# Gate and up of the expert FFNs turned: weights as the loaded operand, copied to a fixed place by VectorE

### What does this kernel compute?

```python
def _L0_ffn_ref(x, router_w, gate_up_w, down_w, ...):   # 16 experts, TOP_K = 2
    top_vals, top_idx = jax.lax.top_k(jnp.einsum('btc,ec->bte', x, router_w), TOP_K)
    gates = jax.nn.sigmoid(top_vals)
    w_full = zeros.at[arange(N)[:, None], sel].add(gw)
    gu = jnp.einsum('nc,ech->neh', xf, gate_up_w)        # 128 -> 2 * 128 per expert
    gate, up = jnp.split(gu, 2, axis=-1)
    h = jax.nn.silu(gate) * up
    out_all = jnp.einsum('neh,ehc->nec', h, down_w)      # 128 -> 128
    moe = jnp.einsum('ne,nec->nc', w_full, out_all)
    shared = silu(x @ shared_gate_w.T) * (x @ shared_up_w.T) @ shared_down_w.T
    return moe + shared

x = x + 0.5 * _L0_ffn_ref(_layernorm(x), ...)
x = x + _L0_attn_ref(_layernorm(x), ...)
x = x + 0.5 * _L0_ffn_ref(_layernorm(x), ...)
```

### What does the change do?

In both expert FFNs the operands of gate and up change places: the weights become the loaded operand and the turned rows the moving one, so gate and up come out with the hidden values on the partitions, ready for the down product. The second transposes, their two PSUM banks, and VectorE's copy of them go, and with them one step of the pipeline (down follows for pair i-2). VectorE copies the gate and up weights of each tile (128 x 256) from SBUF to one of two fixed places in SBUF, a pair ahead, after two register loads of its own. The first transposes get two PSUM banks instead of one. Each tile has now two gate/up products of 128 columns instead of one of 256.

The diff of the first FFN:

```diff
--- before.py
+++ after.py
@@ -763,22 +763,21 @@
     with Scope(nc, tag) as s, nc.Block(no_gpsimd_drain=True) as block:
         rows = [s.sb(f"rows{k}", [P, 2, D]) for k in range(ring)]
         rows_t = [s.sb(f"rows_t{k}", [P, 2 * P]) for k in range(2)]
-        gate = [s.sb(f"gate{k}", [P, 2, FFN_HID]) for k in range(2)]
-        hid = [s.sb(f"hid{k}", [P, 2, FFN_HID]) for k in range(2)]
-        hid_t = [s.sb(f"hid_t{k}", [P, 2 * P]) for k in range(2)]
+        gate = [s.sb(f"gate{k}", [FFN_HID, 2 * P]) for k in range(2)]
+        hid_t = [s.sb(f"hid_t{k}", [FFN_HID, 2 * P]) for k in range(2)]
+        fixed = [s.sb(f"fixed{k}", [P, 2, 2 * FFN_HID]) for k in range(2)]
+        fixed_ready = s.sem("fixed_ready")
         out = [s.sb(f"out{k}", [P, 2, D]) for k in range(2)]
-        t_ps, down_ps = s.ps("t_ps"), s.ps("down_ps")
-        gu_ps = [s.ps(f"gu_ps{k}", [P, 2, 2 * FFN_HID]) for k in range(2)]
-        ht_ps = [s.ps(f"ht_ps{k}") for k in range(2)]
+        t_ps, down_ps = [s.ps(f"t_ps{k}") for k in range(2)], s.ps("down_ps")
+        gu_ps = [s.ps(f"gu_ps{k}", [FFN_HID, 2, 2 * P]) for k in range(2)]
         out_ps = [s.ps(f"out_ps{k}") for k in range(2)]
         arrived = [s.sem(f"arrived{k}") for k in range(ring)]
         stored = [s.sem(f"stored{k}") for k in range(2)]
         turned, turn_copied, gu_done, silu_done, hid_ready = (
             s.sem(n) for n in ("turned", "turn_copied", "gu_done", "silu_done", "hid_ready"))
-        hid_turned, hid_copied, out_done, out_copied = (
-            s.sem(n) for n in ("hid_turned", "hid_copied", "out_done", "out_copied"))
+        out_done, out_copied = (s.sem(n) for n in ("out_done", "out_copied"))
         shared_ready, shared_done, x_updated = s.sem("shared_ready"), s.sem("shared_done"), s.sem("x_updated")
-        units = SharedUnits(s, *shared, banks=(ht_ps, out_ps)) if shared else None
+        units = SharedUnits(s, *shared, banks=((s.ps("unit_ps"), down_ps), out_ps)) if shared else None
         stores = core.ffn_out_rows.rearrange("(a p) d -> p a d", p=P)
 
         @block.gpsimd
@@ -800,14 +799,14 @@
             for n in range(RANK_UNITS, UNITS if shared else 0):
                 units.product(nc, pe, core, n, RANK_UNITS)
             pe.wait_ge(core.experts_loaded, 16 * 2)
-            for i in range(PAIRS + 3):
+            for i in range(PAIRS + 2):
 
                 if i < PAIRS:
                     pe.wait_ge(arrived[i % ring], 32 * (i // ring) + 16 * width(i))
-                    if i >= 1:
-                        pe.wait_ge(turn_copied, i)
+                    if i >= 2:
+                        pe.wait_ge(turn_copied, i - 1)
                     for h in range(width(i)):
-                        last = nc.tensor.transpose(t_ps[:, h * P:(h + 1) * P], rows[i % ring][:, h, :], core.c("ident"))
+                        last = nc.tensor.transpose(t_ps[i % 2][:, h * P:(h + 1) * P], rows[i % ring][:, h, :], core.c("ident"))
                     last.then_inc(turned, 1)
 
 
@@ -817,9 +816,12 @@
                         expert[2 * q + h] = pe.value_load(
                             core.expert_ids[0:1, 2 * q + h:2 * q + h + 1], min_val=0, max_val=FFN_EXPERTS - 1)
                     pe.wait_ge(turn_copied, q + 1)
+                    pe.wait_ge(fixed_ready, q + 1)
                     for h in range(width(q)):
-                        last = nc.tensor.matmul(gu_ps[q % 2][:, h, :], rows_t[q % 2][:, h * P:(h + 1) * P],
-                                                core.gate_up[:, expert[2 * q + h], :], start=True, stop=True)
+                        for g in range(2):
+                            last = nc.tensor.matmul(gu_ps[q % 2][:, g, h * P:(h + 1) * P],
+                                                    fixed[q % 2][:, h, g * FFN_HID:(g + 1) * FFN_HID],
+                                                    rows_t[q % 2][:, h * P:(h + 1) * P], start=True, stop=True)
                     last.then_inc(gu_done, 1)
 
                 q = i - 2
@@ -827,13 +829,6 @@
                     pe.wait_ge(hid_ready, q + 1)
                     if shared and q == 0:
                         pe.wait_ge(units.kept, UNITS - RANK_UNITS)
-                    for h in range(width(q)):
-                        last = nc.tensor.transpose(ht_ps[q % 2][:, h * P:(h + 1) * P], hid[q % 2][:, h, :], core.c("ident"))
-                    last.then_inc(hid_turned, 1)
-
-                q = i - 3
-                if 0 <= q < PAIRS:
-                    pe.wait_ge(hid_copied, q + 1)
                     if q >= 2:
                         pe.wait_ge(out_copied, q - 1)
                     for h in range(width(q)):
@@ -852,21 +847,21 @@
         def _(act):
             for n in range(RANK_UNITS, UNITS if shared else 0):
                 units.keep(nc, act, n, RANK_UNITS)
-            for i in range(PAIRS + 3):
+            for i in range(PAIRS + 2):
                 if i < PAIRS:
                     act.wait_ge(turned, i + 1)
                     if i >= 2:
 
                         act.wait_ge(gu_done, i - 1)
-                    nc.scalar.activation(rows_t[i % 2][:, 0:width(i) * P], t_ps[:, 0:width(i) * P], ACT.Copy).then_inc(turn_copied, 1)
+                    nc.scalar.activation(rows_t[i % 2][:, 0:width(i) * P], t_ps[i % 2][:, 0:width(i) * P], ACT.Copy).then_inc(turn_copied, 1)
                 q = i - 1
                 if 0 <= q < PAIRS:
                     act.wait_ge(gu_done, q + 1)
                     if q >= 2:
 
                         act.wait_ge(hid_ready, q - 1)
-                    nc.scalar.activation(gate[q % 2][:, 0:width(q), :], gu_ps[q % 2][:, 0:width(q), 0:FFN_HID], ACT.Silu).then_inc(silu_done, 1)
-                q = i - 3
+                    nc.scalar.activation(gate[q % 2][:, 0:width(q) * P], gu_ps[q % 2][:, 0, 0:width(q) * P], ACT.Silu).then_inc(silu_done, 1)
+                q = i - 2
                 if 0 <= q < PAIRS:
                     act.wait_ge(out_done, q + 1)
                     if q >= 2:
@@ -877,22 +872,29 @@
 
         @block.vector
         def _(vec):
+            def fix_weights(i):
+
+                mine = [vec.value_load(core.expert_ids[0:1, 2 * i + h:2 * i + h + 1], min_val=0, max_val=FFN_EXPERTS - 1)
+                        for h in range(width(i))]
+                if i >= 2:
+                    vec.wait_ge(gu_done, i - 1)
+                for h in range(width(i)):
+                    last = nc.vector.tensor_copy(fixed[i % 2][:, h, :], core.gate_up[:, mine[h], :])
+                last.then_inc(fixed_ready, 1)
+
+            vec.wait_ge(core.experts_loaded, 16 * 2)
+            fix_weights(0)
             for i in range(PAIRS + 2):
                 q = i - 1
                 if 0 <= q < PAIRS:
                     vec.wait_ge(silu_done, q + 1)
                     if q >= 2:
 
-                        vec.wait_ge(hid_turned, q - 1)
-                    nc.vector.tensor_tensor(hid[q % 2][:, 0:width(q), :], gate[q % 2][:, 0:width(q), :],
-                                            gu_ps[q % 2][:, 0:width(q), FFN_HID:], ALU.mult).then_inc(hid_ready, 1)
-                q = i - 2
-                if 0 <= q < PAIRS:
-                    vec.wait_ge(hid_turned, q + 1)
-                    if q >= 2:
-
                         vec.wait_ge(out_done, q - 1)
-                    nc.vector.tensor_copy(hid_t[q % 2][:, 0:width(q) * P], ht_ps[q % 2][:, 0:width(q) * P]).then_inc(hid_copied, 1)
+                    nc.vector.tensor_tensor(hid_t[q % 2][:, 0:width(q) * P], gate[q % 2][:, 0:width(q) * P],
+                                            gu_ps[q % 2][:, 1, 0:width(q) * P], ALU.mult).then_inc(hid_ready, 1)
+                if i + 1 < PAIRS:
+                    fix_weights(i + 1)
 
                 if shared and i % 4 == 1 and i // 4 < SEQ_TILES:
                     if i == 1:
```

The last FFN has the same edits; of its diff, VectorE's part:

```diff
...
@@ -1973,15 +1971,26 @@
 
         @block.vector
         def _(vec):
+            def fix_weights(i):
+
+                mine = [vec.value_load(core.expert_ids[0:1, 2 * i + h:2 * i + h + 1], min_val=0, max_val=FFN_EXPERTS - 1)
+                        for h in range(width(i))]
+                if i >= 2:
+                    vec.wait_ge(gu_done, i - 1)
+                for h in range(width(i)):
+                    last = nc.vector.tensor_copy(fixed[i % 2][:, h, :], core.gate_up[:, mine[h], :])
+                last.then_inc(fixed_ready, 1)
+
+            fix_weights(0)
             for i in range(PAIRS + 2):
                 q = i - 1
                 if 0 <= q < PAIRS:
                     vec.wait_ge(silu_done, q + 1)
                     if q >= 2:
 
-                        vec.wait_ge(hid_turned, q - 1)
-                    nc.vector.tensor_tensor(hid[q % 2][:, 0:width(q), :], gate[q % 2][:, 0:width(q), :],
-                                            gu_ps[q % 2][:, 0:width(q), FFN_HID:], ALU.mult).then_inc(hid_ready, 1)
+                        vec.wait_ge(out_done, q - 1)
```

(23 more changed lines are left out.)

### What did one profiled run look like?

The page is one execution under the profiler, slowest core; times in us unless marked ns, Lnnn a source line. Parts: engine busy times, 40 slices in busy tenths (PEclk is TensorE's granted clock), DMA queues, the critical chain, the costliest instruction groups (busy, mean ns, idle before and its releaser), DMA issues. The chain is left out here.

```text
span 750.1 us, 10790 instructions
## 1 busy us (share of the span) xinstructions
PE 529.6 (71%) x2860; PEld 401.8 (54%) x2860; DVE 384.9 (51%) x1192; ACT 284.4 (38%) x713; POOL 419.1 (56%) x444
## 2 busy tenths in 40 slices
PE   3988989985238989987149998615756559999800
PEld 3834878873126777876138776413323237878600
DVE  6873444432265999735822122158774225555417
ACT  4745344442234557634022442222534314444400
POOL 6414777762787684101067777517777607777730
PEclk9999999997565999965569999955888769999955
DMA  7260345551111120134011111163111323333238
GB/s 220 72 186 26 114 145 142 157 163 53 42 45 42 45 56 27 54 101 131 10 36 52 54 49 54 39 168 95 47 43 50 99 54 101 104 103 108 78 113 248
DMA packets 88519, 66.12 MB, mean 88 GB/s; under 512 B 10151, under 2 KB 80940, under 8 KB 88461
## 3 DMA queue, kind: packets, MB, share of 16 engines
q1 hardware_dynamic: 75596, 40.85, 19.2%
q0 software_dynamic: 11712, 24.04, 10.4%
q10 hardware_dynamic: 1152, 0.53, 0.2%
HBM read 36.63 MB, written 28.75 MB: 87 GB/s over the span
## 5 line engine op out<-in xcount | busy, mean ns | idle before, releaser
L1893 POOL DMA_INDIRECT ffn_pairs<-ffn_out,ffn_target x79 | 77.4, 980 | 45.5 <-issue 22.0
L792 POOL DMA_INDIRECT ffn_rows<-norm_rows,core_gather_id x79 | 78.3, 991 | 39.2 <-issue 21.9
L299 POOL DMA_INDIRECT attn_back<-ffn_out_rows,core_back_slot x64 | 64.0, 999 | 33.1 <-issue 18.4
L1646 POOL DMA_INDIRECT expert_rows<-front_norm,front_slot_int x64 | 62.4, 975 | 24.9 <-issue 18.4
L1465 POOL DMA_INDIRECT moe_rows<-moe_rows,core_gather_id x40 | 39.1, 978 | 24.9 <-SPq L1442 13.0
L1536 ACT ACTIVATE moe_hid<-moe_hid_ps,core_b 128x320 f32<-128x320 f32 x64 | 33.1, 528 | 52.1 <-PE moe_hid_ps L1509 51.6
L887 DVE TENSOR_TENSOR ffn_hid<-ffn_gate,ffn_gu_ps 128x256 f32<-128x256 f32 (+1 forms) x40 | 16.7, 418 | 68.1 <-ACT ffn_gate L868 68.1
L821 PE MATMUL ffn_gu_ps<-core_gate_up,ffn_rows_t 128*128 x158 | 45.1, 409 | 8.9 <-issue 5.3
L1921 PE MATMUL ffn_gu_ps<-core_gate_up,ffn_rows_t 128*128 x158 | 45.5, 411 | 7.9 <-issue 6.0
L1475 POOL DMA_INDIRECT moe_pairs<-moe_out,core_scatter_id x40 | 39.0, 975 | 16.9 <-issue 11.6
L1521 PE MATMUL moe_out_ps<-core_moe_w,moe_hid 128*128 128x128 f32 x320 | 46.3, 288 | 0.0
(11 more groups left out here) (275 smaller groups left out, 1364.9 us busy)
## 6 DMA issues: line engine op xcount, KB each, us to landing
ffn_rows<-expert_rows SPq DMA_DIRECT2D x79, 64.5 KB, 1.9
ffn_out_rows<-ffn_out SPq DMA_DIRECT2D x39, 128.0 KB, 1.9
core_moe_w<-in_w SPq DMA_DIRECT2D x8, 512.0 KB
moe_pairs<-core_zero SPq DMA_DIRECT2D x4, 1024.0 KB
front_pair<-moe_pairs SPq DMA_DIRECT2D x8, 512.0 KB, 4.7
last_pair<-ffn_pairs SPq DMA_DIRECT2D x8, 512.0 KB, 6.0
core_x<-in_x SPq DMA_DIRECT2D x8, 256.0 KB, 4.7
norm_rows<-front_norm SPq DMA_DIRECT2D x8, 256.0 KB, 2.6
```

The lines of the kernel that those rows point to most:

```text
L299: pool.indirect_dma_start(out=self.got[j % self.depth][:, k, b, :], out_offset=None, in_=self.rows, in_offset=bass.IndirectOffsetOnAxis(ap ...
L792: pool.indirect_dma_start(out=rows[i % ring][:, h, :], out_offset=None, in_=core.norm_rows, in_offset=bass.IndirectOffsetOnAxis(ap=core.ga ...
L1646: pool.indirect_dma_start(out=core.expert_rows, out_offset=bass.IndirectOffsetOnAxis(ap=slot_int[:, j, g:g + 1], axis=0), in_=norm[j % rin ...
L1893: pool.indirect_dma_start(out=core.ffn_pairs, out_offset=bass.IndirectOffsetOnAxis(ap=target[:, n:n + 1], axis=0), in_=out[q % deep][:, h, ...
```

### How fast was the old version?

| what | value |
|---|---|
| time, median of 3 runs | 751.23 us (750.46 to 753.48) |
| the profiled execution: its time, its span | 751.85 us, 750.1 us |
| mean granted clock of TensorE | 0.835 of full speed |
| TensorE matmul / weight load busy | 529.6 us (71%) / 401.8 us (54%) |
| VectorE / ScalarE / GpSimd busy | 384.9 us (51%) / 284.4 us (38%) / 419.1 us (56%) |
| first FFN's gate/up matmuls, first to last start | 75.4 to 173.9 us |
| last FFN's gate/up matmuls, first to last start | 610.5 to 708.9 us |
| mean of the 79 gathers of the first FFN | 991 ns |
| last sum: its loads' first issue, its stores' last end | 722.38 us, 747.1 us |

### Faster or slower?

Change in run time: +0.73%.

| | before | after |
|---|---|---|
| median of 24 runs each | 749.04 us | 755.19 us |
| ratio, 95% interval | | 1.0073 (1.005 to 1.0097) |
| span of the profiled execution | 750.1 us | 753.5 us |
| first FFN: first gather to attention's first gather | 64.6 to 181.4: 116.8 us | 65.9 to 182.9: 117.0 us |
| last FFN: first row load to last scatter | 603.6 to 719.7: 116.1 us | 601.1 to 723.5: 122.4 us |

The change makes the kernel slower by 0.73%, about 5.5 us. The ratio is taken from the fast runs alone and leaves out one slow run of the changed kernel; it is not the quotient of the two medians, which is 1.0082, a difference of 6.2 us. What lies between the FFNs took 4.0 us less in the profile after (422.2 and 418.2 us); the change doesn't touch it, so the two spans differ by less than the medians.

What follows compares the result with a forecast made beforehand. GpSimd's transfers were taken to bound the last FFN and nearly the first. Last FFN +6.5 - 1.7, about +5 us, and first FFN 0 to +2, taken as 0, gave 756 us, between 747 and 767.

Steps and rivals of the forecast that it cites:

- +4.8 us: Last FFN: 6.5 us of stalled transfers less 1.7 us for the earlier first scatter, about +5 us.
- a wait that it had named and given no price: Both FFNs: VectorE's own register loads and copies could also make gate and up wait; no size given.
- GpSimd bounds the last stage: Last FFN: the last sum cannot start before GpSimd's scatters end, about 1.26 us per tile without a pause.
- SBUF copies hold up GpSimd, 5 to 8 us per stage: Both FFNs: VectorE's weight copies stretch GpSimd's transfers by 0.06 to 0.1 us per tile, taken as 6.5 us per stage.
- Gain of about 4 us in the first stage: First FFN: TensorE could win some 7 us without the second transposes, but the gathers allow only about 4 us.
- The first scatter 1.7 us earlier: Last FFN: one step less in the pipeline starts the first scatter about 1.7 us earlier.
- Eight records of 128 columns cost TensorE what four of 256 did: Gate and up in both FFNs: their work on TensorE stays the same, about 0.9 us either way.
- The other side, 745 us if short copies take nothing from GpSimd: Whole kernel: without stalls on GpSimd, gains of 4 and 2 us both stand, giving 745 us; chance of faster 0.18.

### Why the forecast met the time, and its reason did not

The forecast was 756 us, about 5 us more than the 751.23 us of the first three runs before, and the kernel took 755.19 us as against 749.04 us, a ratio of 1.0073 (1.005 to 1.0097), about 5.5 us. That the sum came out near the measurement is luck. For the last FFN it had +4.8 us, from a stall that was hardly there, and +6.3 us were measured, from a wait that it had named and given no price. For the first it set 6.5 us of stall against a gain of 4 us and took the difference, +2.5 us by its own terms, as 0; neither was there, and +0.2 us were measured.

**The main cause.** In the last FFN VectorE became the slowest engine. For each pair of tiles it now does two register loads (514 ns each by its queue's lines) and two copies of weights (about 0.5 us), beside the product, the scatter codes and targets (0.67 us with the product) and the shared FFN's work. Gate/up starts are 2.78 us apart per pair, as against 2.52 us before, while GpSimd needs 2.52 us for the pair's two scatters where nothing stretches them, and took 2.60 us on average before (101.3 us for 39 pairs). The scatters therefore span 109.2 us instead of 101.3 us, and with a first scatter 1.6 us earlier the last FFN is 6.3 us longer. With the register loads replaced by fixed numbers, and nothing else, the scatters spanned 101.5 us and the kernel took 0.9979 (0.995 to 1.0008) of the time before. With the loads kept and the copies cut to one column they spanned 103.9 us, GpSimd waited 1.4 us for targets instead of 11.4 us, and the ratio was 1.0007 (0.9981 to 1.0034). It takes both. VectorE's own wait for ScalarE in the last FFN says the same: 54.5 us before, 43.1 us with the loads alone added, 37.2 us with the copies alone added, and 8.2 us with the change.

**GpSimd bounds the last stage: right for the kernel before, and not looked at again after.** The forecast took that chain and asked only what would stretch its transfers. It named VectorE's register loads and copies as a possible wait, without a price. The rows for one were in the trace before. TensorE's queue did the same register loads in the last FFN (ns min/median/max):

```profile
L1917 PEldq TENSOR_LOAD <-core_expert_ids x79: 295/300/407, 609.1 to 707.6; - x79
L1917 PEldq FUSED_REGOPS  x79: 151/151/152, 609.5 to 707.9; - x79
L1917 PEldq SEQ_ASSERT  x79: 18/18/18, 609.7 to 708.1; - x79
```

That is 0.47 us each. And VectorE's round before could be read where nothing held it up:

```profile
642.29 0.69 DVE L2007 SCALAR_TENSOR_TENSOR core_x<-ffn_down_ps,core_x 128x512 f32<-128x512 f32 x1
643.53 0.42 DVE L1983 TENSOR_TENSOR ffn_hid<-ffn_gate,ffn_gu_ps 128x256 f32<-128x256 f32 x1 [0.55 <-ACT ffn_gate L1964]
643.87 0.15 DVE L1988 TENSOR_TENSOR ffn_code<-ffn_rows,core_valid 128x2 f32<-128x2 int32 x1
644.06 0.16 DVE L1991 TENSOR_TENSOR ffn_target<-ffn_code,core_spare 128x2 int32<-128x2 f32 x1
644.14 0.42 DVE L1998 COPY ffn_hid_t<-ffn_ht_ps 128x256 f32<-128x256 f32 x1
644.48 1.22 DVE L2002 TENSOR_TENSOR phase_shared_gates<-phase_shared_gates,core_moe_w 128x1024 f32<-128x1024 f32 x1
645.72 0.42 DVE L1983 TENSOR_TENSOR ffn_hid<-ffn_gate,ffn_gu_ps 128x256 f32<-128x256 f32 x1
```

These are start us and us of the last FFN before the change. A pair is 0.95 us (643.53 to 644.48), and the shared FFN adds, once in four pairs, 1.24 us and about 0.65 us, 0.47 us per pair: 1.42 us. With two loads at TensorE's price (0.94 us), two copies (0.5 us), and without the copy removed (0.34 us), 2.52 us is the sum, as much as GpSimd's unstretched step, so there was next to no room left. With the 1.2 us that the loads really took it is 2.78 us, the pace measured.

**SBUF copies hold up GpSimd, 5 to 8 us per stage: the size is wrong, about 0.6 us.** The ratio of 0.49 us of stall to 1.22 us of work came from one long product and was carried over to copies of 0.28 us. With the copies alone added to the kernel before, in both FFNs, the gathers spanned 100.2 us (before 101.1) and the scatters 101.4 us (before 101.3), and 66 of the 79 gathers took 0.94 or 0.95 us. With the change itself the mean gather was 990 ns (before 991) and the mean scatter 994 ns (before 980), 1.1 us over 79 scatters. What a transfer loses is not in proportion to the length of VectorE's operation: a transfer that is stretched has started during a product or a copy and ends 0.80 to 0.84 us after the end of that operation (of two copies, the one in which it started), and one that runs already is not stretched. Beside the product of 108.54 to 109.76 us the gather of 109.14 us ended at 110.57 us, 0.81 us later; beside copies that ended at 108.45 us one ended at 109.27 us, 0.82 us later. Undisturbed it takes 0.94 us, so it loses what is left of the operation at its start, less about 0.13 us: up to 1.0 us beside the product (1.94 us in all for the longest before the change), and beside a copy of 0.28 us at most 0.15 us by this estimate, 0.12 us as measured. Only 15 of 158 transfers were caught so in the run with the copies alone. The Trainium skill, page "SBUF — State Buffer", section "Who interferes with whom", says that VectorE in such a copy and GpSimd exclude each other for the whole instruction, and that the one that comes second waits. The trace agrees for the transfers that start second, with these 0.82 us; the error was to take a stall per microsecond of work from one long operation.

**Gain of about 4 us in the first stage: wrong, it was nothing.** TensorE did become quicker: where nothing held it up, gate/up starts were 1.93 us apart (169.11, 171.04 us), as against 2.10 us before (170.00, 172.10 us). But the gathers span 101 us before and after, and TensorE's weight loads now wait for them, 4.1 us in place of 0.3 us. At the end the shorter pipeline let TensorE finish 9.4 us after the last gather's start instead of 10.7 us. There the last result, with two output tiles only, waited for a store: 2.8 us instead of 1.0 us. With the change in the first FFN alone the ratio was 0.9985 (0.9965 to 1.0006), and the stage took 116.8 us either way. In this FFN VectorE has no codes and targets to make, and its round fits within the gathers' 2.5 us: the loads leave a gap of 0.96 us there, less where VectorE has work queued, and 0.96 + 0.5 + 0.34 for the product + 0.47 for the shared FFN is 2.27 us.

**The first scatter 1.7 us earlier: right.** It came 13.2 us after the first row load instead of 14.8 us, 1.6 us earlier, and was lost again to the slower pace behind it.

**Eight records of 128 columns cost TensorE what four of 256 did: right.** From the gate/up start to the next product it was 0.97 us, before 0.96 us.

**The other side, 745 us if short copies take nothing from GpSimd: wrong although its condition all but held.** The copies took next to nothing from GpSimd, and the kernel was slower all the same. Even without register loads it was at 0.9979, an interval that still holds 1. There the last FFN did keep its earlier start and took 114.8 us instead of 116.1 us, but the gain of 4 us in the first has nowhere to come from, as GpSimd's gathers pace it.

How much of the loss belongs to the loads and how much to the copies has no single answer: it is what their sum exceeds GpSimd's pace by. Added alone to the kernel before, the loads gave 1.002 (0.9996 to 1.0045) and the copies 1.0016 (0.9995 to 1.0036), both not clear of no change, and the whole 1.0073. That VectorE's time also reaches the results through TensorE's wait for the weights (13.2 us) is read from the waits; it was not tried apart.

### What carries over to other kernels?

When work moves to an engine that is not the bottleneck, add up that engine's whole round for one step, with the register loads and checks of its queue, which no busy time shows, and compare it with the bottleneck's step. An engine that was busy for 53% of the stage (50.1 of 94 us) was its slowest here. A gap of constant length in front of an operation, under changing names of releasers, is the queue's own work; the queue's lines tell it. And a stall beside another engine's operation is not carried over to a shorter one by a ratio: here it is what is left of the operation when the transfer starts, so short operations cost far less than their share.

### What did the runs show of the hardware?

- A register load on VectorE's queue is 301 ns, and 514 ns with its address and check; two in a row left the engine idle for 1.2 us in the last FFN, whoever the wait is put down to. Behind a long operation part of it is hidden: with the loads alone the gap before an operation of the last FFN was between 0.83 and 1.23 us, and in the first FFN of the changed kernel it was 0.96 us, and 0.17 to 0.41 us where the product ahead of the loads followed a longer operation without a gap.
- A 128 x 256 float32 copy from SBUF to SBUF mostly takes VectorE 0.27 to 0.29 us, where the same shape from PSUM takes 0.42 us.
- An indirect transfer of GpSimd that starts while VectorE is in such a copy, or in a 128 x 1024 product with both inputs in SBUF, ends 0.80 to 0.84 us after that operation. Undisturbed it takes 0.94 to 0.96 us. The copy stretches it by up to 0.12 us, the product by up to 1.0 us (1.97 us beside a product of 1.22 us that had begun 0.07 us before it); one that already runs when the copy begins is not stretched.
